# The weighted sum of four attention heads as two jobs of two heads, in a new order of TensorE's work

**Profile.** How to read it: one execution, slowest core, us unless ns; L and a number is a source line. 1 busy time by engine, 2 the same in 40 slices (tenths; PEclk the granted TensorE clock), 3 DMA queues, 4 the chain that set the end, 5 groups by cost and what they waited for, 6 DMA issues and landing times.

```text
span 1062.0 us, 18732 instructions
## 1 busy us (share of the span) xinstructions
PE 1012.0 (95%) x6056; PEld 446.0 (42%) x6056; DVE 919.9 (87%) x1436; ACT 804.1 (76%) x1553; POOL 414.6 (39%) x511
## 2 busy tenths in 40 slices
PE   3699999999999999999999999989899999999998
PEld 1123222222222222223222222223487788788786
DVE  3989999999999999999999998995588889877875
ACT  2078888888888888888888888777567766766654
POOL 5232232653223323323233331002266656655564
PEclk8589999999999999999999999999799999999999
DMA  5353562542534516335255252300431441343250
GB/s 134 79 100 78 126 127 62 108 86 62 111 81 92 111 40 129 84 65 113 61 111 93 51 106 74 55 13 2 160 137 45 179 170 45 146 170 115 77 179 20
DMA packets 72337, 100.84 MB, mean 95 GB/s; under 512 B 9712, under 2 KB 61680, under 8 KB 70192
## 3 DMA queue, kind: packets, MB, share of 16 engines
q1 hardware_dynamic: 71536, 98.93, 37.0%
q10 hardware_dynamic: 704, 0.72, 0.2%
HBM read 69.47 MB, written 30.15 MB: 94 GB/s over the span
## 4 chain that ended last, share of the span: by engine, by line
PE 77%; DVE 17%; issue 3%; ACT 1%; DMA 1%; SPq 0%; POOL 0%; ACTq 0%; DVEq 0%; POOLq 0%
PE pv_ps L1132 20%; PE ring_ps L1120 14%; DVE neg_max L730 13%; PE pair_ps L1107 9%; PE ring_ps L1139 4%; PE ring_ps L1141 4%; PE ring_ps L1140 4%; PE pair_ps L1092 3%; PE pv_ps L1212 3%; PE pv_ps L1214 3%; PE pv_ps L1213 3%; PE ring_ps L1069 2%; PE ring_ps L1072 2%; PE ring_ps L1076 2%; PE pair_ps L1139 1%
## 5 line engine op out<-in xcount | busy, mean ns | idle before, releaser
L730 DVE TENSOR_REDUCE neg_max<-pair_ps 128x2 f32<-128x1024 f32 x512 | 598.9, 1220 | 35.4 <-PE pair_ps L1107 32.7
L1044 ACT ACTIVATE probs<-ring_ps 128x512 f32<-128x512 f32 x1024 | 538.1, 603 | 92.5 <-PE ring_ps L1120 80.0
L1120 PE MATMUL ring_ps<-rows_all 50*128 50x512 bf16 x1024 | 281.0, 387 | 3.7 <-ACT probs L1044 1.5
L1132 PE MATMUL pv_ps<-probs,v_all 128*32 128x512 f32 x2048 | 277.4, 614 | 0.8 <-ACT ctxT L920 0.2
L1107 PE MATMUL pair_ps<-rows_all 48*128 48x512 bf16 x1024 | 231.2, 394 | 26.6 <-DVE neg_max L730 14.6
L1120 PEld LDWEIGHTS ring_ps<-rows_all 50*128 50x128 bf16 x1024 | 72.5, 94 | 271.1 <-ACT probs L1044 206.9
L601 POOL TENSOR_TENSOR gate_wgt<-gate_act,rows_all 128x512 f32<-128x512 f32 x88 | 113.5, 1292 | 107.0 <-ACT gate_act L999 106.9
L1107 PEld LDWEIGHTS pair_ps<-rows_all 48*128 48x128 bf16 x1024 | 52.2, 94 | 130.7 <-DVE neg_max L730 70.2
L659 POOL CAST max_split<-neg_max 128x32 bf16<-128x32 f32 x32 | 6.7, 209 | 254.5 <-DVE neg_max L730 254.5
L999 ACT ACTIVATE gate_act<-ring_ps 128x512 f32<-128x512 f32 x128 | 77.2, 603 | 12.4 <-PE ring_ps L1141 12.1
L1139 PE MATMUL ring_ps<-xnT_hi,w_gu_hi 128*128 128x512 f32 x192 | 80.7, 420 | 0.6 <-DVE hidden_lo L876 0.6
(11 more groups left out here) (125 smaller groups left out, 1281.6 us busy)
## 6 DMA issues: line engine op xcount, KB each, us to landing
rows_all<-route_scratch SPq DMA_DIRECT2D x11, 1536.0 KB, 10.9
q_scratch<-q_split SPq DMA_DIRECT2D x96, 128.0 KB, 2.4
rows_all<-q_scratch SPq DMA_DIRECT2D x62, 192.0 KB, 5.4
rows_all<-k_scratch SPq DMA_DIRECT2D x62, 192.0 KB, 6.0
k_scratch<-k_split SPq DMA_DIRECT2D x92, 128.0 KB, 2.4
v_all<-route_scratch SPq DMA_DIRECT2D x5, 1536.0 KB, 8.6
rows_all<-route_scratch SPq DMA_DIRECT2D x11, 512.0 KB, 7.5
xin<-n_L_attn_embeddings_dram SPq DMA_DIRECT2D x16, 256.0 KB, 8.0
```

The source lines that it names most:

```text
L730: nc.vector.reduce_max(neg_max[:, half, :, pair, t], pair_of(("max", b, n)), AX.X, negate=True).then_inc(pair_taken, 1)
L1044: nc.scalar.activation(probs[:, g % 2, k % GH], slot(("score", b, k)), ACT.Exp, scale=SCALE).then_inc(probs_done, 1)
L1120: nc.tensor.matmul(slot(("score", b, GH * u + j)), k_rows[b % 2][rows, pair, t * 128:(t + 1) * 128], q_rows[b % 2][rows, pair, :], start=T ...
L1132: last = nc.tensor.matmul(pv_ps[32 * j:32 * j + 32, :], v_ext[b % 2][:, t, GH * grp + j], probs[:, u % 2, j], start=t == 0, stop=t == NT - 1)
```

**Timings so far.**

| what | value |
|---|---|
| time, median of 3 runs | 1064.8 us (1058.9 to 1064.91) |
| the profiled execution's own time | 1063.82 us |
| its span in the trace | 1062.0 us |
| TensorE matmul busy | 1012.0 us (95%) |
| VectorE busy | 919.9 us (87%) |
| ScalarE busy | 804.1 us (76%) |
| weighted sum (L1132), 2048 matmuls | 277.4 us |
| scores (L1120), 1024 matmuls | 281.0 us |
| scores for the maxima (L1107), 1024 matmuls | 231.2 us |
| reduction to the maximum (L730), 512 instructions | 598.9 us |
| exponential (L1044), 1024 instructions | 538.1 us |

**Computes.**

```python
def attn(embeddings, w_qkv):                    # embeddings: (16, 512, 128), layer-normed
    result = (embeddings @ w_qkv).reshape(b, s, 3, 16, 8)
    q, k, v = (jnp.transpose(result[:, :, i], (0, 2, 1, 3)) for i in range(3))
    scores = jnp.einsum('bnqd,bnkd->bnqk', q, k) / jnp.sqrt(jnp.float32(h))
    probs = jax.nn.softmax(scores, axis=-1)
    ctx = jnp.einsum('bnqk,bnkd->bnqd', probs, v)
    return jnp.transpose(ctx, (0, 2, 1, 3)).reshape(b, s, h)
...
x = x + attn(_layernorm(x), L0_attn_w_qkv)
x = x + ffn(_layernorm(x), L0_ffn_gate_w, L0_ffn_gate_up_proj, L0_ffn_down_proj)
```

**Change tried.** The job w becomes two jobs: wa multiplies heads 0 and 1 of the unit, wb heads 2 and 3. Each waits only for the probabilities of its own two heads, and the second one alone signals that the unit is done. The table ORDER is written out anew with both, and the positions of the other jobs in it differ too.

```diff
--- before.py
+++ after.py
@@ -49,22 +49,22 @@
 
     LEAD = 12
     ORDER = (
-        "s0 s1 s2 take3 m0 w stats s3",
-        "s0 v m1- s1 m0 outv s2 w s3",
-        "s0 turn3 s1 m1- s2 s3 m0",
-        "s0 w- s1 s2 m1- w s3 m0",
-        "s0 m1- s1 s2 w take0 m0 s3 x outx outmaxT1 m1 maxT1",
-        "s0 s1 m0 s2 w s3 m1",
-        "s0 m0 s1 s2 w s3",
-        "s0 m1- q m0 outq s1 s2 m1 w s3",
-        "s0 turn0 s1 s2 m0 s3 take1 m1 w",
-        "s0 s1 m0 s2 w s3 m1",
-        "s0 m0 s1 s2 w s3",
-        "s0 turn1- s1 m1- s2 w s3",
-        "s0 m0- s1 outk m1- k s2 m0 s3 take2 w",
-        "s0 m1- s1 outmaxT0 maxT0 m0 w s2 s3 turn2+",
-        "s0 m1- s1 m0 s2 s3 w",
-        "s0 m1- s1 s2 m0 s3 w m1",
+        "s0 m0 s1 wa s2 s3 take3 m1 wb",
+        "s0 s1 m0 v wa outv s2 stats s3 m1 wb",
+        "s0 m0 s1 wa s2 s3 m1 wb",
+        "s0 s1 turn3+ wa s2 s3 m0 wb",
+        "s0 m1- s1 wa s2 m0 s3 wb take0+ m1",
+        "s0 outx x outmaxT1 wa m0 maxT1 s1 s2 m1 wb s3",
+        "s0 m0 q outq s1 m1 wa s2 s3 m0+ wb",
+        "s0 s1 m1 wa s2 s3 wb m0+",
+        "s0 m1 s1 wa s2 s3 take1 wb turn0+",
+        "s0 s1 s2 m0 wa turn1 s3",
+        "s0 m1- wb- s1 m0 s2 wa s3 m1",
+        "s0 wb- s1 m0 s2 wa m1 wb s3",
+        "s0 k m0 outk s1 m1 s2 wa s3 take2 wb m0+ maxT0 outmaxT0",
+        "s0 s1 turn2 wa s2 m1 s3 wb",
+        "s0 s1 m0 wa s2 m1 s3 wb",
+        "s0 s1 m0 wa s2 m1 s3 wb",
     )
 
     BATCH_OF = {"stats": 2, "x": 2, "q": 2, "k": 2, "v": 1, "maxT0": 1, "maxT1": 0}
@@ -96,8 +96,8 @@
                     yield "score", g // UNITS, GH * (g % UNITS) + int(name[1:])
                 elif name[0] == "m" and name[1:].isdigit() and 0 <= g + LEAD < UNITS * B:
                     yield "max", (g + LEAD) // UNITS, 2 * ((g + LEAD) % UNITS) + int(name[1:])
-                elif name == "w" and 0 <= g - 1 < UNITS * B:
-                    yield "weigh", (g - 1) // UNITS, (g - 1) % UNITS
+                elif name in ("wa", "wb") and 0 <= g - 1 < UNITS * B:
+                    yield "weigh", (g - 1) // UNITS, 2 * ((g - 1) % UNITS) + "ab".index(name[1])
                 elif name[:4] in ("take", "turn"):
                     grp = int(name[4:])
                     b = (g - NT * (grp + 1)) // UNITS
@@ -1120,18 +1120,20 @@
                     nc.tensor.matmul(slot(("score", b, GH * u + j)), k_rows[b % 2][rows, pair, t * 128:(t + 1) * 128],
                                      q_rows[b % 2][rows, pair, :], start=True, stop=True).then_inc(scored, 1)
 
-                def weigh(b, u):
-
+                def weigh(b, part):
+
+                    u, later = divmod(part, 2)
                     grp, t = divmod(u, NT)
-                    pe.wait_ge(probs_done, TILES * b + GH * (u + 1))
-                    if u == 0:
+                    pe.wait_ge(probs_done, TILES * b + GH * u + 2 * (later + 1))
+                    if part == 0:
                         pe.wait_ge(v_done, b + 1)
-                    if t == 0 and NG * b + grp > 0:
+                    if not later and t == 0 and NG * b + grp > 0:
                         pe.wait_ge(ctxT_done, NG * b + grp)
-                    for j in range(GH):
+                    for j in range(2 * later, 2 * later + 2):
                         last = nc.tensor.matmul(pv_ps[32 * j:32 * j + 32, :], v_ext[b % 2][:, t, GH * grp + j],
                                                 probs[:, u % 2, j], start=t == 0, stop=t == NT - 1)
-                    last.then_inc(pv_done, 1)
+                    if later:
+                        last.then_inc(pv_done, 1)
 
                 def project(where, b, e, columns):
 
```

**Outcome.** New time over old: 1.181, so slower.

The changed kernel takes 1254.38 us (median of 4 runs, 1254.17 to 1255.16) against 1061.93 us for the kernel before (median of 4 runs, 1058.9 to 1064.91): a ratio of 1.181 with a 95% interval of 1.177 to 1.186, slower by 192 us. The forecast was 1265 us.

The account below looks back on a forecast made before the run. It took TensorE to bound the attention (375.12 of 380 us busy), VectorE close behind. A second job and form change, +1.05 us a unit, less waits, gave net +0.8 us, about +205 us over 256 units: 1265 us, range 1205 to 1300.

Parts of the forecast that it names:

- The price of the half job: Weighted sum in attention: a job of two heads needs the same two rounds as four heads, estimated 0.9 to 0.99 us.
- The change of form: TensorE in attention: one more change per unit between row-paired bf16 scores and the weighted sum's form, about 0.1 us.
- What TensorE waited before: Attention units: TensorE waits about 0.15 to 0.25 us a unit, which the finer order can at best remove.
- The sum: Whole attention: +1.05 us of TensorE per unit against the waits, net +0.8 us, 256 units, about +205 us.
- The new order: Job order in attention: the finer order can at best remove TensorE's waits of about 0.15 to 0.25 us a unit.
- The rival, matmuls paced by their issue: Weighted sum: eight matmuls at 0.99 / 8 us each, half job 0.5 us, about 1045 us; faster by over 1%: 0.05.

**Why the prediction was right, and where it was not.**

The main cause of the +192 us: a weighted-sum job of two heads holds TensorE for 0.98 us, as long as one of four heads (0.99 us), since its matmuls need the same two rounds, which start 0.45 us apart, and only half of the column groups work in them. A unit pays this twice once other jobs stand between the halves. Three runs show it. With the two jobs back to back in the old order the kernel took 1061.11 us, the time of before. With one other job between them in the old order it took 1342.88 us. With one job a unit, but its four heads in only two column groups in three units of four, it took 1214.85 us: such a job then needed four rounds and 1.84 us.

- **The price of the half job**, forecast at 0.9 to 0.99 us, about 0.95 in the sum: right, 0.98 us measured. Its ground was right too: four products that together take no longer (0.99 us) than one of full width (1.06 us) run side by side, and then two of them take as long as four.
- **The change of form**, forecast at 0.1 us per extra job: right in size. The first row pair behind a sum holds the chain for 0.32 us, the next one 0.22. The forecast had it ahead of the sum, but a pair there takes 0.22 us, and the one pair of 0.42 us came soon after a wait for VectorE. The Trainium skill, "TensorEngine Tiling (Array Packing)", Tiling Modes, Key Properties, says that a change of tiling mode drains TensorE; the 0.10 us agree with that, though no run parts a drain from another delay of a first matmul.
- **What TensorE waited before**, forecast at 0.15 to 0.25 us a unit, of which the sum took back all 0.25: near in size. In the stretch from 300 to 680 us a unit went from 2.70 to 3.50 us, +0.80, where the extra job and change are 0.98 + 0.10 = 1.08, so 0.28 us were won back. VectorE, 18.7% of the chain before, is gone from it. But not all of the 0.28 need be waits: four scores were busy for 1.09 us a unit before and 0.98 after, and the new order has fewer stretches in which the half-height matmuls (scores and maxima, at row 0 or row 64) are odd in number, so that one of them runs alone: 4 in a batch, where the old one has 6. No run parts the two.
- **The sum**, +205 us for 256 units: measured +192 us. (1064.8 + 205 is 1270; the forecast was put at 1265.) It held for 231 of the 256 units: the kernel before was through them at 680 us, the changed one at 867 us, 187 us later or 0.81 us a unit. The last 25 units should have added 20 us and added about 4. The kernel before was slow in them, with TensorE idle for 8.65 of 78 us and a granted clock of 0.89, where the changed one had TensorE busy for 81.02 of 82 us at 1.00. The forecast carried the 0.8 us of the middle over to all units. No run isolates what the idle time and the clock are worth there.
- **The new order**, taken as able to do no more than remove waits: this step missed. The order has an effect of its own in both directions, which cancelled in part. With the new order and the sum left whole the kernel took 1103.57 us, 43 us more than before: a unit's four scores then come with no sum among them into three buffers, and ScalarE's exponential enters the chain with 6.7% of the stretch; whether that is the whole of the 43 us stays open. From there the split costs 151 us more, less than the 205 of the forecast: the split also fills waits that this order has by itself, as TensorE was idle for 13.5 of 380 us with the whole sum and for 0.5 us with the split one. Around the split sum the new order helps: against the split in the old order with one job in each gap (1342.88 us) it is 88.5 us faster. Nearly all of its gaps hold an even number of half-height matmuls, which run in pairs at rows 0 and 64. Four scores are busy for 0.98 us a unit there and for 1.27 us with odd scores in the gaps. That is 74 us in 256 units, less 10 us that the matmuls for the maxima give back.
- **The rival, matmuls paced by their issue**, at 1045 us: excluded. By it, eight matmuls cost the same in two column groups as in four; they took 1.84 us instead of 0.99. The 1045 us do not follow from the forecast's own terms either: waits of 0.15 to 0.25 us in 256 units are 38 to 64 us, and without them 1064.8 us would be 1001 to 1026.

**What to carry to other kernels.**

Where small products run side by side in separate column groups, the price is that of the rounds: count how many matmuls go through the fullest group, not how many there are. Such a set may be cut into several jobs with waits of their own as long as nothing stands between them; one other job inside makes it pay its rounds again, here 0.98 us each time. The same goes for row pairs, by the traces, though no run tested it alone: a gap that takes an odd number of half-height matmuls leaves the other half of the rows without work once, so fill gaps by pairs. And a cost per unit that is read in the middle of a kernel need not hold at its end: look at the last units too.

**What the runs showed that was not expected.**

- A wait of its own on the second half cost nothing measurable (ratio 1.0007, 0.9991 to 1.0023).
- Within one job the matmuls start by rounds and not head by head: four at 502.60 us and four 0.46 us later, where the program has one call for each head's product. The traces do not tell whether the compiled order or TensorE makes it so.
- A single score of 50 rows between two sums holds the chain for 0.32 us, as long as two of them, at row 0 and row 64, do.
- An order of jobs is good only for the lengths of the jobs in it: the same table costs 43 us with a whole sum, and is 88.5 us better than the other one tried with the sum split.
